# A perceiver block on eight cores: the keys' projection placed first, normalisation and queries between its tiles

**Trace summary.** How to read it: one execution, slowest core, us unless ns; L and a number is a source line. 1 busy time by engine, 2 the same in 40 slices (tenths; PEclk the granted TensorE clock), 3 DMA queues, 4 the chain that set the end, 5 groups by cost and what they waited for, 6 DMA issues and landing times. The chain is left out here.

```text
span 1894.0 us, 24636 instructions; the slowest of 8 cores (1880.4 to 1894.0 us)
## 1 busy us (share of the span) xinstructions
PE 1721.4 (91%) x9270; PEld 1018.3 (54%) x9270; DVE 1190.3 (63%) x1286; ACT 978.8 (52%) x1565; POOL 837.4 (44%) x398
## 2 busy tenths in 40 slices
PE   4999879999999999999999999996979983599999
PEld 2788667774333333333333333334856763378887
DVE  4576624444777677777777777725437745677776
ACT  2234223334666666666666666673315531266675
POOL 0000000004989988999999999971016611000000
PEclk9999989999999999999999999998989996699999
DMA  5699987557654445454544445311733405069995
GB/s 168 224 282 293 301 199 215 178 167 173 140 111 92 94 104 122 105 122 105 122 105 97 96 102 123 86 42 45 259 92 104 131 1 200 6 208 333 337 332 196
DMA packets 171098, 294.15 MB, mean 155 GB/s; under 512 B 14114, under 2 KB 92578, under 8 KB 157602
## 3 DMA queue, kind: packets, MB, share of 16 engines
q1 hardware_dynamic: 170980, 292.58, 54.9%
HBM read 231.37 MB, written 61.16 MB: 154 GB/s over the span
## 5 line engine op out<-in xcount | busy, mean ns | idle before, releaser
L697 DVE CUSTOM_DVE_ANT_0 ps<-ps,xa_bias 128x2048 f32<-128x2048 f32 x256 | 588.7, 2300 | 280.8 <-PE ps L515 280.8
L685 POOL TENSOR_TENSOR xa_sums<-xa_p,xa_sums 128x1024 f32<-128x1024 f32 x294 | 699.0, 2378 | 77.0 <-ACT xa_p L664 40.7
L664 ACT ACTIVATE xa_p<-ps 128x512 f32<-128x512 f32 x1024 | 543.4, 598 | 265.3 <-PE ps L558 261.1
L574 PE MATMUL ps<-xa_p,xa_v 128*32 128x512 f32 x2048 | 377.3, 612 | 0.0
L576 PE MATMUL ps<-xa_p,xa_ones 128*32 128x512 f32 x704 | 372.9, 612 | 0.0
L558 PE MATMUL ps<-xa_q,xa_k 98*128 98x512 f32 x1024 | 347.9, 439 | 1.0 <-ACT xa_q L634 0.7
L558 PEld LDWEIGHTS ps<-xa_q,xa_k 98*128 98x128 f32 x1024 | 167.8, 189 | 266.3 <-ACT xa_p L664 221.3
L685 POOL TENSOR_TENSOR xa_sums<-xa_p 128x1024 f32<-128x1024 f32 x16 | 38.2, 2386 | 451.2 <-ACT xa_p L664 451.1
L515 PE MATMUL ps<-xa_km,xa_qm 32*128 32x512 f32 x1024 | 130.4, 498 | 23.5 <-DVE xa_mx L697 23.5
L595 PE MATMUL ps<-w_wv_hi,xa_k 128*128 128x512 f32 x512 | 132.8, 402 | 20.0 <-DVE xa_k L714 20.0
L1489 DVE TENSOR_TENSOR ex_w_lo<-m_parts,ex_w_hi 128x2048 fp32r<-128x2048 f32 x64 | 146.0, 2282 | 2.2 <-ACT ex_w_hi L1462 2.2
(11 more groups left out here) (201 smaller groups left out, 2309.0 us busy)
## 6 DMA issues: line engine op xcount, KB each, us to landing
m_parts<-in_w_gate_up SPq DMA_DIRECT2D x64, 1024.0 KB, 7.6
xa_k<-scr_k SPq DMA_DIRECT2D x192, 256.0 KB
c_raw<-in_ctx SPq DMA_DIRECT2D x32, 1024.0 KB, 11.7
xa_km<-scr_k SPq DMA_DIRECT2D x64, 256.0 KB, 5.8
scr_v<-xa_p SPq DMA_DIRECT2D x16, 1024.0 KB, 5.7
xa_v<-scr_v SPq DMA_DIRECT2D x32, 512.0 KB, 8.7
scr_k<-proj_khi SPq DMA_DIRECT2D x15, 1024.0 KB, 10.0
scr_k<-proj_klo SPq DMA_DIRECT2D x15, 1024.0 KB, 13.0
```

Of the source, the lines that this page charges most:

```text
L574: nc.tensor.matmul(g["ps"][j * XD:(j + 1) * XD, O, :], m["v"][:, n % 2, tile, :], weights(n, tile), start=(group == 0), stop=(tile + 3 >= ...
L664: nc.scalar.activation(m["p"][:, pair % RING, tile % 2 * BANK:(tile % 2 + 1) * BANK], g["ps"][:, SCORES + slot_of["score", n, tile] % SBAN ...
L685: nc.gpsimd.tensor_tensor(mine, m["p"][:, pair % RING, :], mine if i > 1 else m["p"][:, (n * PAIRS + on_pool[n][0]) % RING, :], ALU.add).t ...
L697: nc.vector.tensor_tensor_reduce(out=products, in0=products, in1=m["bias"][:, c].rearrange("p r x -> p (r x)"), scale=1.0, scalar=-3.0e38, ...
```

**Timings so far.**

| | us |
|---|---|
| median of 3 runs | 1898.29 (1893.63 to 1919.15) |
| the profiled execution | 1895.74 |
| span of its slowest core, core 2 | 1894.0 |
| spans of all cores | 1880.4 to 1894.0 |
| TensorE (PE) busy | 1721.4 (91%) |
| VectorE (DVE) busy | 1190.3 (63%) |
| ScalarE (ACT) busy | 978.8 (52%) |
| GpSimd (POOL) busy | 837.4 (44%) |

**Task.**

```python
x = x + xattn(layernorm(x), ctx, ctx, mask)   # x 512 x 512, ctx 8192 x 512 for each batch element
x = x + attn(layernorm(x))
x = x + ffn(layernorm(x))                     # 8 experts

def xattn(q, k, v, mask):                     # 16 heads of 32
    qm = split_heads(q @ Wq.T + bq)
    km = split_heads(k @ Wk.T + bk)
    vm = split_heads(v @ Wv.T + bv)
    scores = where(mask, qm @ km.T / sqrt(32), -1e8)
    return merge_heads(softmax(scores) @ vm) @ Wo.T + bo
```

**Patch.**

`cross_queries` is gone and the first call of `normalise_rows` too. `project_context` loads Wk and context tile 0 first and starts with the keys; the moments of x are taken in tile 1, the normalised rows in tile 2, the transposes stand behind tile 3 and one of four query products ahead of each of tiles 6 to 9. The low part of Wv is made on GpSimd. Behind the last tile's keys, its values are formed from the same parts and stored; the next stage forms the values of 15 tiles. The order of the three passes of keys is hi·hi, lo·hi, hi·lo.

```diff
-def cross_queries(nc, g, xT, ins, scr, w, c, early):
...
+    STATS_IN, ROWS_IN, TURN_BEHIND, QUERIES_IN, WV_IN = 1, 2, 3, 6, 2
...
+            sp.dma_start(w["wk"][:], ins["xWk"]).then_inc(s["wk"], 16)
+            load(0)
+            load_mask(0)
+            sp.dma_start(w["bk"][:], ins["xbk"]).then_inc(s["bk"], 16)
+            sp.dma_start(g["x"][:], ins["x"].rearrange("(t p) d -> p t d", p=P)).then_inc(s["x"], 16)
+            sp.dma_start(g["ident"][:], ins["ident"]).then_inc(s["x"], 16)
+            load(1)
+            load_mask(1)
+            sp.dma_start(w["wq"][:], ins["xWq"]).then_inc(s["wq"], 16)
+            sp.dma_start(w["bq"][:], ins["xbq"]).then_inc(s["wq"], 16)
+            sp.dma_start(m["mask"][:], ins["mask"].rearrange("b (p c) -> (b p) c", c=NB * CTX // P)).then_inc(s["rowmask"], 16)
             load(2)
-            for j in range(TILES):
+            sp.dma_start(w["wv"][:], ins["xWv"]).then_inc(s["wv"], 16)
...
             last = TILES - 1
             for f in range(KT):
                 sp.wait_ge(s["klo"], last * KT + f + 1)
...
+            sp.wait_ge(s["vout"], NC4)
+            sp.dma_start(scr["v"][last].rearrange("h p c -> p h c"), formed.rearrange("p h c e -> p h (c e)")).then_inc(s["vstored"], 16)
+            sp.wait_ge(s["vstored"], 16)
...
         @block.tensor
         def _(pe):
-            passes = ((w["wk_hi"], c["hi"]), (w["wk_hi"], c["lo"]), (w["wk_lo"], c["hi"]))
+            passes = ((w["wk_hi"], c["hi"]), (w["wk_lo"], c["hi"]), (w["wk_hi"], c["lo"]))
...
+            pe.wait_ge(s["whi"], 1)
+            pe.wait_ge(s["hi"], 1)
+            for f in range(KT):
+                keys_pass(0, f, 0)
...
+            for j in range(1, TILES):
+                pe.wait_ge(s["lo"], j + 1)
                 for f in range(KT):
...
+                    for i in range(3):
+                        keys_pass(j, f, i)
+                if j == TURN_BEHIND:
+                    turn_rows()
+                if QUERIES_IN <= j + 1 < QUERIES_IN + KT:
+                    query(j + 1 - QUERIES_IN)
+            pe.wait_ge(s["wvlo"], 1)
+            for t in range(NC4):
+                form_values(t)
...
+            act.wait_ge(k_stored[TILES % 2], 32 * TILES // 2)
+            for t in range(NC4):
+                act.wait_ge(s["vprod"], t + 1)
+                nc.scalar.copy(formed[:, :, t, :], g["ps"][:, EXTRA + t, :].rearrange("p (h d) -> p h d", h=XH)).then_inc(s["vout"], 1)
...
     VT = CTX // BANK
+    VF = VT - 1
...
-            for j in range(VT):
+            for j in range(VF):
                 for t in range(NC4):
                     form_values(j, t)
```

More of the change, by code:

```diff
@@ L86, in fetch, with normalise_rows @@
     return 16 * len(transfers)
-def normalise_rows(nc, g, tag, xT=None, split=None, keep=None, first=(), early=()):
+def normalise_rows(nc, g, tag, xT=None, split=None, keep=None):
     with ExitStack() as ctx:
-        s = semaphores(nc, ctx, f"ln{tag}", "landed stats aggr var sd rstd rows turned hi")
+        s = semaphores(nc, ctx, f"ln{tag}", "var sd rstd rows turned hi")
         m = buffers(nc, ctx, f"ln{tag}", ve=([P, ROWS], F32),
@@ L99, in normalise_rows @@
         block = ctx.enter_context(nc.Block())
[L101 to L108, removed]
         @block.vector
         def _(dve):
[L112 to L120, removed]
             nc.vector.tensor_scalar(m["ve"][:], g["moments"][:, :, 1], EPS, None, ALU.add).then_inc(s["var"], 1)
@@ L149, in _ @@
                                g["ps"][:, t, :].rearrange("p (k c) -> p k c", k=KT)).then_inc(s["hi"], 1)
-def cross_queries(nc, g, xT, ins, scr, w, c, early):
-    with ExitStack() as ctx:
[L156 to L218, removed]
@@ L221, in project_context @@
[L221 to L228, removed]
+def project_context(nc, g, ins, scr, w, c, rows, xT):
+    TILES = NB * CTX // BANK
+    NC4 = BANK // P
+    EXTRA = 4
+    STATS_IN, ROWS_IN, TURN_BEHIND, QUERIES_IN, WV_IN = 1, 2, 3, 6, 2
+    with ExitStack() as ctx:
+        s = semaphores_again(nc, ctx, "proj", "in0 in1 m0 m1 wk wq wv x bk rowmask fold whi wlo hi lo kprod kfull khi klo ks0 ks1 ones bias bias16 "
+                             "stats aggr var sd rstd rows turned xt qprod qfull qhi qlo stored qs0 qs1 wvlo vprod vout vstored")
+        raw_in, mask_in, k_stored, q_stored = (s["in0"], s["in1"]), (s["m0"], s["m1"]), (s["ks0"], s["ks1"]), (s["qs0"], s["qs1"])
+        m = buffers(nc, ctx, "proj", kfull=([P, 2, BANK], F32), khi=([P, 2, KT, BANK], F32R), klo=([P, 2, KT, BANK], F32R),
+                    qfull=([P, BANK], F32), qhi=([P, 2, BANK], F32R), qlo=([P, 2, BANK], F32R), mask=([P, NB * CTX // P], U8),
+                    bias=([P, NB * CTX // P], F32R), bias16=([P, NB * CTX // P], BF16), ones=([P, CTX // P], F32R),
+                    ve=([P, ROWS], F32), sd=([P, ROWS], F32), rstd=([P, ROWS], F32))
+        formed = words(m["khi"][:, TILES % 2]).rearrange("p k c -> p (k c)").rearrange("p (h t d) -> p h t d", h=XH, t=NC4)
@@ L233, in load, with load_mask, store_query @@
             def load(j):
-                if j >= 4:
-                    sp.wait_ge(s["lo"], j - 3)
+                if j >= 2:
+                    sp.wait_ge(s["lo"], j - 1)
                 sp.dma_start(c["raw"][:, j % 2], ins["ctx"][j % TILES]).then_inc(raw_in[j % 2], 16)
-            load(2)
-            for j in range(TILES):
+            def load_mask(j):
+                sp.dma_start(c["mask"][:, j % 2], ins["mask_tiles"][j].partition_broadcast(P)).then_inc(mask_in[j % 2], 16)
+            def store_query(n):
+                sp.wait_ge(s["qlo"], n + 1)
+                for i, part in enumerate((m["qhi"], m["qlo"])):
+                    sp.dma_start(scr["q"][i, n * P:(n + 1) * P], words(part[:, n % 2])).then_inc(q_stored[n % 2], 16)
+            sp.dma_start(w["wk"][:], ins["xWk"]).then_inc(s["wk"], 16)
[9 more added lines that the diff above has]
+            sp.dma_start(m["mask"][:], ins["mask"].rearrange("b (p c) -> (b p) c", c=NB * CTX // P)).then_inc(s["rowmask"], 16)
+            load(2)
+            sp.dma_start(w["wv"][:], ins["xWv"]).then_inc(s["wv"], 16)
+            sp.dma_start(g["fold"][:], ins["fold"]).then_inc(s["fold"], 16)
+            sp.wait_ge(s["ones"], 1)
+            sp.dma_start(scr["minus"].rearrange("o (p c) -> (o p) c", p=P), words(m["ones"][:])).then_inc(s["stored"], 16)
+            for j in range(TILES - 1):
                 par = j % 2
@@ L242, in _ @@
                     load(j + 3)
-                if j == TILES - 1:
-                    break
                 sp.wait_ge(s["klo"], j * KT + KT)
                 if j + 2 < TILES:
-                    sp.dma_start(c["mask"][:, par], ins["mask_tiles"][j + 2].partition_broadcast(P)).then_inc(mask_in[par], 16)
+                    load_mask(j + 2)
                 for part, keys in enumerate((m["khi"], m["klo"])):
                     sp.dma_start(scr["k"][part, j].rearrange("(f p) c -> p f c", p=P), words(keys[:, par])).then_inc(k_stored[par], 16)
+                if j == STATS_IN:
+                    sp.wait_ge(s["bias"], 1)
+                    sp.dma_start(scr["maskbias"].rearrange("b (p c) -> (b p) c", c=NB * CTX // P), words(m["bias"][:])).then_inc(s["stored"], 16)
+                    sp.wait_ge(s["bias16"], 1)
+                    sp.dma_start(scr["bias16"].rearrange("b (p c) -> (b p) c", c=NB * CTX // P), m["bias16"][:]).then_inc(s["stored"], 16)
+                if QUERIES_IN <= j < QUERIES_IN + KT:
+                    store_query(j - QUERIES_IN)
             last = TILES - 1
@@ L254, in _ @@
                     sp.dma_start(scr["k"][part, last, f * P:(f + 1) * P], words(keys[:, last % 2, f])).then_inc(k_stored[last % 2], 16)
+            sp.wait_ge(s["vout"], NC4)
+            sp.dma_start(scr["v"][last].rearrange("h p c -> p h c"), formed.rearrange("p h c e -> p h (c e)")).then_inc(s["vstored"], 16)
+            sp.wait_ge(s["vstored"], 16)
+            sp.wait_ge(s["fold"], 16)
+            sp.wait_ge(s["stored"], 16 * 3)
+            for stored in q_stored:
+                sp.wait_ge(stored, 32 * KT // 2)
             for par in range(2):
-                sp.wait_ge(raw_in[par], 16 * TILES // 2)
+                sp.wait_ge(raw_in[par], 16 * (TILES // 2 + 1))
                 sp.wait_ge(k_stored[par], 32 * TILES // 2 + (32 * (KT - 1) if par == last % 2 else 0))
@@ L260, in _ @@
         def _(pe):
-            passes = ((w["wk_hi"], c["hi"]), (w["wk_hi"], c["lo"]), (w["wk_lo"], c["hi"]))
-            for j in range(TILES):
-                if j >= 2:
-                    pe.wait_ge(s["lo"], j - 1)
-                for f in range(KT):
-                    if j > 0:
-                        pe.wait_ge(s["kfull"], j * KT + (f + 1 - KT))
-                    n = 0
-                    for weights, tile in passes:
-                        for k in range(KT):
-                            last = nc.tensor.matmul(g["ps"][:, f, :], weights[:, k, f * P:(f + 1) * P], tile[:, j % 2, k, :],
```

(160 more changed lines are left out.)

4 lines of the change are left out of this document (2 added, 2 removed).

**Predicted.** The prediction took TensorE to bound the keys' stage, 211 us up to the handover, with the DMA queue just inside at 209. Its terms, 37 - 20 + 2.4, gave about 19.5 us saved: 1878 us, range 1868 to 1891.

**Outcome.** The kernel now needs 1.0% less time.

| | before | after |
|---|---|---|
| median | 1898.29 us (1893.63 to 1919.15) | 1871.4 us (1867.92 to 1893.95, 5 runs) |
| ratio | | 0.9895, 95% interval 0.9863 to 0.9927 |
| the profiled execution | 1895.74 us | 1893.95 us |
| span of its slowest core | 1894.0 us | 1892.2 us (core 3) |
| spans of all cores | 1880.4 to 1894.0 us | 1855.2 to 1892.2 us |

The kernel is faster: by the ratio 1.05%, 20 us with an interval of 14 to 26; the two medians lie 26.9 us apart. Timed again beside the experiments, it stood at 1871.48 us against 1897.95: ratio 0.9864 (0.9841 to 0.9888), 26 us with an interval of 21 to 30. The intervals of the two timings overlap. The ratios compare fast executions alone and leave out those over 1.5% longer in which a die showed a lower clock: 2 of 13 of the kernel before, 3 of 11 with the values moved alone.

The account below looks back on a forecast made before the run.

Parts of the forecast that it names:

- The earlier start: Start of the keys' stage: needing only Wk and context tile 0, the first key product comes at about 14.6 us, 37 us earlier.
- The moved transposes and query products: Between tiles of keys: transposes (3.7 us) and query products (16.3 us) cost TensorE the same there, at most 20 us together.
- The handover: Between the keys' stage and the next: the moved values cover the last keys' landing; 13 us against 15.4, gaining 2.4 us.
- The moved tile cancels: Behind the last keys: the last tile's values take 11 us there and are missing from the next stage.
- The DMA queue, just inside TensorE's time: Up to the handover: some 60 MB at 287 GB/s take 209 us, just inside TensorE's 211.
- The way to a slower kernel: Up to the handover: the queue gives only 227 GB/s, 60 MB take 264 us, values begin 21 us later; about 1908 us.

**Why the prediction was right.**

The main cause of the gain is that the keys no longer wait for normalisation and queries: the median core's first key product starts 36.4 us earlier (49.8 to 13.4 us), TensorE pays 15.3 us of it back between the tiles, and what is left comes through to the first scores with 26.3 us. With this half of the change alone, the last tile's values left in the next stage, the kernel took 1873.65 us, 24.3 less than the kernel before. The whole change took 1871.4 us where 1878 was forecast with a range of 1868 to 1891. The forecast had the mechanism, a gain of 37 - 20 + 2.4 = 19.5 us; the measured terms are 36.4 - 15.3 + 4.5 = 25.6. The two terms that were off, by 4.7 and 2.1 us, were off the same way, which is why the time lies near the lower end of the range.

**The earlier start (forecast 37 us, near 14.6 us).** Right in size: 36.4 us, to 13.4. That the difference fits so well is in part luck. The forecast read 51.55 us before the change in one core, where the median core has 49.8, and took 8.09 and 4.6 us for the landing of two megabytes, where Wk had landed at 6.68 and the context tile 4.0 us later; the two errors cancel.

**The moved transposes and query products (forecast at most 20 us).** The mechanism was right, the size was not; this is the largest miss. The stage of the keys grew by 15.3 us. The forecast took 3.7 us for the transposes and 16.3 for four query products from the kernel before, where they stood first. Busy time of TensorE at those query products (busy and count, granted clock, DMA share, GB/s), in core 2 and then in core 0:

```profile
23.40:28.30 4.90, 4.90 (x6) 1.00 0.52 161
28.30:39.60 11.30, 11.30 (x27) 1.00 0.37 136
...
23.00:26.00 3.00, 3.00 (x4) 0.50 0.15 22
26.20:38.00 11.80, 11.80 (x29) 1.00 0.54 187
```

In core 2 the first six matmuls took 0.82 us each and the later ones 0.43. Its rows say 1.00 for both, but its trace has no record of the clock before 28.1 us, and a stretch without a record reads 1.00. Core 0 has the record: its first four ran at a granted clock of 0.50, the lower of the two levels (1.2 GHz), after TensorE had stood still for 7.4 us, and the others at 1.00. Between tiles of keys, where TensorE has been multiplying for long, all matmuls of a query product take 0.43 us, 3.44 for one and 13.8 for four. The sixteen transposes take 1.9 us there and a wait of 1.0 behind them for VectorE, instead of 3.7 at the start of the program, again half the pace. That is 16.7 us. The tiles of keys themselves kept their price, also with the other order of the passes: from a tile's first product to the next tile's it is 10.88 us in both kernels, and 14.35 with a query product behind the tile. The half pace at the start is not saved either, the first keys bear it: their first four matmuls took 2.05 us before and the first sixteen 6.46 after, where four take 1.07 later. The stage grew by less than 16.7 us because it was not as free of gaps before as the forecast's one core showed: in cores 1, 3, 5 and 7 TensorE lost 2.0 to 2.5 us in waits that end in stores of keys. Against the four other cores (176.2 us) the growth is 17 us. Those waits are gone after the change. With the query products cut to a small matmul each they came back, larger (6.4 to 10.0 us), which fits that the products' time lets the queue catch up.

**The handover (forecast 2.4 us).** Right in kind, half in size: the pause fell from 16.7 to 12.2 us, 4.5 us. The forecast read the pause before in one core, 15.4 us, where the median core has 16.7, and put the one after at 13, where it is 12.2. Putting the last tile's values back into the next stage cost 4.1 us at the first scores (2.2 us by the medians of the time), and moving them alone in the kernel before brought 3.8 us there and 1.5 by the time. This half of the change is worth 2 to 4 us of the whole.

**The moved tile cancels.** Right: 11.2 us more between the last key product and the next stage beside the pause, 11.3 us less in that stage (medians of the cores).

**The DMA queue, just inside TensorE's time.** Right, and shown by leaving work out. With full queries, loading only half of each of 14 context tiles (7.3 MB less) moved the last key product by no more than 0.4 us, so that TensorE sets the pace. With queries cut to one small matmul each, some 13 us of products less, it came only 3.0 us earlier (206.9 to 203.9) at a DMA share of up to 1.04 with 291 GB/s, and TensorE lost 6.4 to 10.0 us in waits that end in stores of keys and 1.7 to 3.4 more at a granted clock of 0.50 behind them; with both at once it came at 194.5. The two walls stand 3 us apart. The way to a slower kernel, a queue that gives only 227 GB/s with eight cores at work from the first microsecond, did not come about: core 5 moved 290 GB/s between 13 and 60 us and 57 MB in the first 207 us (276 GB/s). The 227 GB/s of the early stretch before the change was what was asked of the queue there, at a share of 0.72, and not what it can give. That could have been read from the row, and the range need not have reached up to 1891 us on its account.

The Trainium skill, "DMA: Bandwidth & Descriptors", section "Bandwidth", holds that two cores that share an HBM domain and stream together get about 358 GB/s each. The traces don't contradict it and show less: with loads and stores mixed and a DMA share of 0.88 to 0.99, the keys' stage of the changed kernel moved 256 to 308 GB/s a core (second timing, stretches of 47 to 80 us between 13 and 200 us).

**What to carry to other kernels.**

When a serial prologue feeds only a later stage, start the stage that needs nothing of it and pay for the prologue's products between its tiles: the gain is the earlier start less what the products cost there, here 36.4 - 15.3 us. Price moved products by rows from a stretch in which the engine has been busy, not from the place that they come from, where it may just have stood still: here the 20.0 us of the first place were 16.7 in the second. Compare the time of one matmul between stretches, as a granted clock of 1.00 can mean that nothing was recorded. Before cutting the stage further, look for the second wall: here 13 us less on TensorE brought 3 us, since the DMA engines were full.

**What the runs showed of the hardware beside that.**

Pairs of cores can lose time to a lower clock while their neighbours do not. In the profiled execution after the change, cores 2 and 3 had a granted clock of 0.81 from 16.4 and 19.3 us, 4 and 6 us behind their first product, to 241 us, and cores 0, 1 and 4 to 7 had 1.00 in the same stretches up to 200 us with the same work. Core 3:

```profile
60.00:120.00 60.00, 60.00 (x222) 46.72 (x221) 37.58 (x41) 20.18 (x26) 2.20 (x1) 0.81 0.78 232
120.00:200.00 80.00, 80.00 (x291) 62.99 (x290) 46.49 (x57) 24.86 (x32) 0.00 (x0) 0.81 0.84 242
```

It got through 291 matmuls in 80 us where core 5 got through 347, and its last key product started at 235.9 us instead of 206.5. Its whole span is 24 us longer than the median of cores 4 to 7, 1892.2 against 1868.2. The engine had been multiplying without a gap; the stretch ended in the middle of the last tile's values, with TensorE busy on both sides of it. The level is neither of the two of 1.2 and 2.4 GHz but one between them.

It belongs neither to the keys' stage nor to this change. In the same execution cores 0 and 1 had 0.81 from 1800 us to their end, and with the context loads halved cores 4 and 5 had it in two stretches between 1304 and 1467 us. Core 1 of the first and core 4 of the second:

```profile
1805.00:1865.00 60.00, 59.86 (x282) 50.92 (x282) 36.74 (x33) 31.47 (x42) 0.00 (x0) 0.81 0.62 208
...
1310.00:1370.00 60.00, 60.00 (x230) 50.01 (x229) 21.61 (x27) 14.36 (x20) 0.00 (x0) 0.81 0.42 152
```

The kernel before had two or more cores at a mean clock of 0.937 to 0.945 in four of seven executions of its last timing. The Trainium skill, "TensorE: Matmul & The Clock Gate", section "Seeing it yourself", tells of such a third state, a peak-current limiter at 13/16 of the clock (0.8125) that takes a whole die once three of its cores multiply densely. The level agrees with the 0.81 here. The rest does not agree with these traces: all eight cores multiplied densely in the keys' stage of every profile, and in all of them but one none was at 0.81 there, and where 0.81 was granted, two cores of a die had it and the other two did not. What picks the execution and the pair is open.

The engine that issues a transfer can be held up too: with the query products cut to one small matmul each, core 1 took 4.33 to 4.94 us to issue the store of a query's high part behind two stores of keys, at a DMA share of 1.00 between 99 and 142 us. In the changed kernel the same instruction took it 1.07 to 1.13 us at a share of 0.98, and in core 2 of the kernel before 0.32 us, with no stores of keys about. A share near 1 alone does not bring the 4 us; what does is open.

With the query products cut so, the first scores came at 413.5 us, 1.7 us later than in the changed kernel, though the stage of the keys had ended 3 us earlier. The values' stage took it back (185.8 us against 181.8, medians of the cores). In six cores TensorE waited 3.7 to 5.5 us there, mostly for VectorE, against 1.3 to 4.1 over the cores of the changed kernel, and in five of them the granted clock was 0.50 for 3.4 or 6.8 us between 254 and 298 us, as it was in no core of the changed kernel between 237 and 414 us. Why VectorE was late there is open.
